# Joining the sums at a group's fifth maximum, and all eight score units ahead of the products with V

### What is the reference?

```python
xn = _layernorm(x)
q, k, v = split(xn @ w_qkv.T)                       # 16 heads, head_dim 32
scores = jnp.einsum('bhqd,bhkd->bhqk', q, k) * scale
scores = jnp.where(causal, scores, jnp.finfo(scores.dtype).min)
probs = jax.nn.softmax(scores, axis=-1)
attn = jnp.einsum('bhqk,bhkd->bhqd', probs, v)      # then @ w_o.T
inter = gelu(xn @ Wg.T) * (xn @ Wu.T)               # 4-bit weights with scales
x = x + attn @ w_o.T + inter @ Wd.T
```

### Which lines change?

VectorE's join of the sums moves from in front of a group's last maximum to in front of the fifth (`S_BUFS` is 4). On TensorE, in groups without turned maxima, the last unit moves from behind the products to in front of the row sums and products; groups with turned maxima keep it behind.

```diff
                 units = units_of(k)
                 for n in units:
-                    if n == units[-1]:
+                    if n == units[min(S_BUFS, len(units) - 1)]:
                         join_sums(k)
                     unit_max(n)
...
                 for t in TURNS[k]:
                     turn_max(*t)
+                if not TURNS[k]:
+                    some_units(7, 8)
                 if k and not DIAG[GS * (k - 1) % NS]:
                     row_sums(k - 1)
                 for g in range(GS * k, GS * k + GS):
                     product_v(g)
                 if DIAG[GS * k % NS]:
                     row_sums(k)
-                some_units(7, 8)
+                if TURNS[k]:
+                    some_units(7, 8)
```

### What does the profiler show before the change?

How to read it: one execution, slowest core, us unless ns; L and a number is a source line. 1 busy time by engine, 2 the same in 40 slices (tenths; PEclk the granted TensorE clock), 3 DMA queues, 4 the chain that set the end, 5 groups by cost and what they waited for, 6 DMA issues and landing times.

```text
span 1798.7 us, 28378 instructions
## 1 busy us (share of the span) xinstructions
PE 1763.6 (98%) x10176; PEld 1346.1 (75%) x10176; DVE 1237.7 (69%) x1834; ACT 715.2 (40%) x1171; POOL 752.2 (42%) x716
## 2 busy tenths in 40 slices
PE   7999999999999999999999999999999999999998
PEld 6886666656556556888888888888888888888887
DVE  5526888888888889686676567567567666666654
ACT  3324666666666665233223232323233223222322
POOL 1432888888888886122122222222222222222221
PEclk9999999999999999999999999999999999999999
DMA  8775044144143111511110110110110010010002
GB/s 280 223 230 156 10 105 84 28 105 84 29 105 83 29 40 60 182 30 36 35 35 0 35 35 0 35 35 0 35 35 14 21 35 28 7 35 0 1 1 94
DMA packets 75615, 108.55 MB, mean 60 GB/s; under 512 B 24912, under 2 KB 44992, under 8 KB 72384
## 3 DMA queue, kind: packets, MB, share of 16 engines
q1 hardware_dynamic: 75520, 107.34, 22.1%
HBM read 74.04 MB, written 29.59 MB: 58 GB/s over the span
## 4 chain that ended last, share of the span: by engine, by line
PE 59%; DVE 0%; ACT 0%; issue 0%; ACTq 0%
PE p_up L52 7%; PE p_v L52 7%; PE p_up L51 7%; PE p_v L51 7%; PE p_up L50 7%; PE p_v L50 7%; PE p_s L51 6%; PE p_s L52 6%; PE p_s L50 6%; PE p_s L345 0%; PE p_s L339 0%; PE p_s L340 0%; PE p_v L339 0%; PE p_v L345 0%; PE p_v L340 0%; PE p_up L339 0%
## 5 line engine op out<-in xcount | busy, mean ns | idle before, releaser
L1392 POOL TENSOR_SCALAR poly<-poly 128x1024 f32<-128x1024 f32 (+1 forms) x65 | 72.4, 1114 | 800.8 <-ACT poly L1349 800.8
L736 POOL TENSOR_TENSOR e_sum<-e_sb 128x512 f32<-128x512 f32 (+1 forms) x244 | 304.4, 1271 | 75.5 <-ACT e_sb L819 39.1
L902 DVE TENSOR_REDUCE max_part<-p_s 128x1 f32<-128x512 f32 x384 | 247.1, 683 | 62.2 <-PE p_s L1013 61.3
L819 ACT ACTIVATE e_sb<-p_v 128x512 f32<-128x512 f32 (+3 forms) x427 | 216.1, 549 | 119.6 <-PE p_v L1041 59.1
L1455 DVE SCALAR_TENSOR_TENSOR inter<-inter,gate 128x1024 f32<-128x1024 f32 (+1 forms) x65 | 78.6, 1209 | 241.1 <-ACT inter L1355 240.3
L50 PE MATMUL p_v<-xn_hi,w_hi 128*128 128x512 f32 x512 | 199.2, 389 | 0.0
L51 PE MATMUL p_v<-xn_lo,w_hi 128*128 128x512 f32 x512 | 199.2, 389 | 0.0
L52 PE MATMUL p_v<-xn_hi,w_lo 128*128 128x512 f32 x512 | 199.2, 389 | 0.0
L50 PE MATMUL p_up<-xn_hi,w_hi 128*128 128x512 f32 x512 | 199.2, 389 | 0.0
L51 PE MATMUL p_up<-xn_lo,w_hi 128*128 128x512 f32 x512 | 199.2, 389 | 0.0
L52 PE MATMUL p_up<-xn_hi,w_lo 128*128 128x512 f32 x512 | 199.2, 389 | 0.0
(11 more groups left out here) (190 smaller groups left out, 3486.7 us busy)
## 6 DMA issues: line engine op xcount, KB each, us to landing
k_stack<-qk_scratch SPq DMA_DIRECT2D x42, 256.0 KB, 7.6
qk_scratch<-out_hi SPq DMA_DIRECT2D x32, 256.0 KB, 2.6
qk_scratch<-out_lo SPq DMA_DIRECT2D x32, 256.0 KB, 3.3
q_stack<-qk_scratch SPq DMA_DIRECT2D x24, 256.0 KB, 6.5
xn_lo_scratch<-xn_lo SPq DMA_DIRECT2D x4, 1024.0 KB, 5.2
v_stack<-in_gate_up_s SPq DMA_DIRECT2D x64, 64.0 KB, 2.3
xn_lo<-xn_lo_scratch SPq DMA_DIRECT2D x4, 1024.0 KB, 13.8
scales<-in_gate_up_s SPq DMA_DIRECT2D x64, 64.0 KB, 2.5
```

The source lines that it names most:

```text
L736: nc.gpsimd.tensor_tensor(*operands(k, i), ALU.add).then_inc(pool_summed, 1)
L819: nc.scalar.activation(e_sb[:, x % E_BUFS, 0:w], bank_st(x)[:, 0:w], ACT.Exp, scale=SCALE).then_inc(exp_done, 1)
L902: nc.vector.reduce_max(part, p_s[:, slot[n] % S_BUFS, 0:w], AX.X).then_inc(maxed, 1)
L1392: nc.gpsimd.tensor_scalar(part_of(poly, h, parts), part_of(poly, h, parts), GELU_A, 1.0, ALU.mult, ALU.add).then_inc(poly_done, 1)
```

### How long did it take before?

| | us |
|---|---|
| time, median of 3 (lowest, highest) | 1799.53 (1797.9, 1799.81) |
| time of the profiled execution | 1800.45 |
| its span | 1798.7 |
| TensorE busy in the span | 1763.6 (98%) |
| VectorE busy | 1237.7 (69%) |
| GpSimd busy | 752.2 (42%) |
| ScalarE busy | 715.2 (40%) |

### What did the forecast say?

The prediction took TensorE, busy 98% of the span, as the bound. It counted on 5 of the 13.8 us that TensorE waits for VectorE: 1799.5 - 5 = 1794.5 us, with a range of 1788 to 1800 us.

### Did it help?

New time over old: 1.0077, so slower.

The changed kernel takes 1812.72 us (six runs, 1812.21 to 1814.61) against 1799.28 us for the kernel before (six runs, 1797.9 to 1799.81): 13.4 us slower, ratio 1.0077, 95% interval 1.0065 to 1.0089. The time lies outside the range, and on the other side of no change than forecast.

What follows compares the result with a forecast made beforehand.

Steps and rivals of the forecast that it cites:

- the range: Whole kernel: predicted time between 1788 and 1800 us, around 1794.5 us.
- on the other side of no change than forecast: Whole kernel: forecast faster, 1794.5 us from 1799.5; chances 0.56 faster by over 0.2%, 0.32 within, 0.12 slower.
- The priced term: TensorE's weight loads in attention: wait 5.8 + 4.5 us for VectorE's maxima and 3.5 us for sums, 13.8 us in all.
- a join some 1.6 us earlier falls into GpSimd's idle time and is shorter: VectorE's joining adds, 3.23 us beside GpSimd's adds: moved earlier they fall into GpSimd's idle 1.60 us and get shorter.
- 5 of the 13.8 us that TensorE waits for VectorE come back: TensorE's weight loads: 5 of 13.8 us of waits for VectorE saved, giving 1794.5 us.
- The eighth unit ahead of the products was to fill VectorE's idle time: About 43 groups without turned maxima: VectorE, idle 50.8 us for scores before, gets four full banks to reduce during products.
- these waits stay: TensorE's weight loads: waits for ScalarE's exponentials, 36.3 us for one bank pair, stay and may take back part of the gain.
- The way to a slower kernel that was named: Eighth score before products: 0.2 us late in 43 groups loses about 9 us against 3 gained, 1805 us; slower had 0.12.

Runs made afterwards that it cites:

- two of the experiments: Both against the changed kernel: GpSimd's normalising multiply cut to one column, 1800.12 us; joins of groups 24, 28, 44, 48, 64, 68 back before the last maximum, 1809.31 us.
- the six late joins' own 2.4 us: Changed kernel with the join at the fifth maximum only in groups 24, 28, 44, 48, 64, 68: 1803.05 us, against 1800.68 us with the eighth unit alone.

### Why was the prediction wrong?

The main cause: moving the join to the fifth maximum made the kernel 13.4 us slower (1812.72 against 1799.28 us), because VectorE now waits for GpSimd's adds with four maxima still to do, takes none of them meanwhile, and TensorE waits for the banks of those maxima. With the join moved alone the kernel took 1812.82 us against 1799.12 us; with the eighth unit moved alone it took 1800.68 us.

- **What the join waits for was left out.** The prediction looked at which engine is idle when the join would run, and counted an early join as shorter. It did not ask when the join's inputs are there. Before the change VectorE waited 0.2 us for GpSimd in all joins together; after it, 17.1 us in ten of 48, up to 2.7 us each. The priced term was the 13.8 us that TensorE waits for VectorE; VectorE's wait for GpSimd had no price at all. Three maxima of slack were given away (0.68 us each at full width, so up to 2 us). In one group of the changed kernel the join waits 2.69 us and TensorE's next weight load 2.78 us, although the scores of the fifth maximum were there 2 us before the join began.
- **The loop through the third engine was left out.** In groups that close a batch of row maxima the join went ahead of the row maximum that GpSimd splits before it goes on to the adds of the next join. GpSimd's waits for row maxima rose from 6.4 to 22.1 us. So an early join makes GpSimd late for the next early join. With the join put back behind the row maximum in those groups only, the kernel took 1804.30 us, 8.4 us less than with the whole change. With GpSimd's normalising multiply (1.3 us) cut to one column instead, it took 1800.12 us, 12.6 us less. Six groups (24, 28, 44, 48, 64 and 68) had lost 14.4 us, more than the whole; they were 12.7 us shorter by it; 2.9 us more lie in the last two groups, for a reason that isn't shown, and other groups took 2.5 us back. Both delays, the late row maximum and the multiply, stand in front of the same adds.
- **That a join some 1.6 us earlier falls into GpSimd's idle time and is shorter** came from one group's timeline. Over all 96 adds VectorE's busy time in them went from 106.3 to 104.1 us, 2 us in all of attention. The shortening did come where it was read: groups 7, 17, 27 and so on to 67, one in ten, are 0.8 to 1.2 us shorter, 7.0 us in all, as their joins are (the pair of group 27 takes 1.28 us, while GpSimd idles 1.73 us, and took 3.19 us before). Other joins have moved beside GpSimd's adds: the pair of group 43 takes 3.04 us, and took 1.32 us before. Groups 3, 13, 23 and so on to 63 are 0.6 us longer each, 4.4 us in all. One stretch was taken for all groups. The Trainium skill's "GPSIMD Engine Reference", section 1, Specifications, lists GpSimd's SBUF interfaces as shared with VectorE, with contention for VectorE instructions that have two SBUF inputs; the trace agrees, with 3.04 us for a pair of adds beside GpSimd's and 1.28 us for such a pair while GpSimd idles.
- **That 5 of the 13.8 us that TensorE waits for VectorE come back** missed in sign, by the first two of these steps. The waits for maxima alone rose from 10.3 to 30.3 us.
- **The eighth unit ahead of the products was to fill VectorE's idle time.** Moved alone it left VectorE idle for scores 73.1 us (52.0 + 21.1; before 68.4) and gave 1.0009 (1.0000 to 1.0019). What stayed as well is TensorE's wait for exponentials, in the weight loads for the transposed scores: 36.4 + 18.8 us with that edit and 36.3 + 18.6 us without. The prediction said that these waits stay, and that was right.
- **The way to a slower kernel that was named was the wrong one.** It had the eighth unit (the group's last score matmul for a maximum) stall in front of the products, for 1805 us. That edit alone costs at most 0.2%. GpSimd isn't in it, and the join's wait for GpSimd is what the loss hangs on.
- **TensorE's clock was left out.** It is a small term here. In two of the three groups where TensorE idled 2.3 us in the changed kernel its granted clock then fell from 1.00 to 0.50, and these two lost 3.9 us each, the third 2.6 us. The other way, in the kernel before the clock was 0.50 from 669.5 to 673.5 us, in group 73; with the whole change, the join alone or the unit alone it stayed at 1.00 there, and the group was 1.9, 1.7 and 1.9 us shorter. About 2.6 us lost this way stand against 1.9 us gained.

Open: why the clock fell behind two of the three equal idle times and not behind the third; why the last two groups got shorter in two of the experiments; and how the 10 us beyond the six late joins' own 2.4 us divide among the other early joins.

### What carries over to other kernels?

Before an instruction is moved ahead on an engine that takes them in order, as VectorE does here, write down when each of its inputs is ready, in every kind of group and not in one sample. Here the join had 0.2 us of waits in all, and the three maxima (2 us) in front of it were its slack. Then follow what the moved instruction now stands in front of: if another engine needs that to make the moved one's next input, the delay goes round. Groups of the same loop differ by what else the helper engine does in them; the ten joins that waited all come in the group behind one with a split or a multiply of GpSimd's.

### What did the runs show of the hardware that was not expected?

The two joining adds on VectorE (128x512 f32, both inputs in SBUF) take 1.28 us as a pair while GpSimd is idle, and 2.9 to 3.5 us when GpSimd's own adds run beside them (2.87 us at 480.14, 3.45 us at 355.10). A small GpSimd subtraction of the split (128x8 f32) stretches as well: 0.54 us beside a join against 0.20 us without one. Maxima read from PSUM don't show this: 0.68 us in both kernels.

Three idle times of TensorE of the same length (2.3 us, groups 24, 44 and 64 of the changed kernel) were followed by a granted clock of 1.00 once and 0.50 twice; the 0.50 lasted from 483.5 to 487 us and from 623.5 to 627 us and cost about 1.3 us each.
